# A state-space layer with a gated MLP on one core: new orders of work, two residual buffers, a last part by token halves, and another lead-in

**Profile.** How to read it: one execution, slowest core, us unless ns; L and a number is a source line. 1 busy time by engine, 2 the same in 40 slices (tenths; PEclk the granted TensorE clock), 3 DMA queues, 4 the chain that set the end, 5 groups by cost and what they waited for, 6 DMA issues and landing times.

```text
span 1962.9 us, 40142 instructions
## 1 busy us (share of the span) xinstructions
PE 1777.8 (91%) x15616; PEld 1205.0 (61%) x15616; DVE 1705.2 (87%) x1924; ACT 1665.8 (85%) x2899; POOL 1496.4 (76%) x848
## 2 busy tenths in 40 slices
PE   4769999999999998999989999998999989898987
PEld 2446665666656575666666656576666666566664
DVE  4799898989989899898989999899998989989852
ACT  5798889898898979889898888989888898988941
POOL 2787977778797877977777797877878777798830
PEclk8899999999999999999999999999999999999998
DMA  6030121211112120131212012121111212021000
GB/s 193 3 109 1 3 108 14 98 24 51 69 4 98 25 97 24 4 117 4 97 25 95 25 3 97 25 97 24 45 76 3 97 25 97 24 64 46 1 23 11
DMA packets 171036, 100.54 MB, mean 51 GB/s; under 512 B 139344, under 2 KB 157008, under 8 KB 162656
## 3 DMA queue, kind: packets, MB, share of 16 engines
q1 hardware_dynamic: 170848, 97.98, 17.3%
HBM read 88.52 MB, written 9.44 MB: 50 GB/s over the span
## 4 chain that ended last, share of the span: by engine, by line
PE 38%; DVE 24%; ACT 18%; issue 10%; POOL 5%; DMA 5%; ACTq 0%; DVEq 0%; SPq 0%; POOLq 0%
PE ring L865 14%; DVE h L702 12%; PE tp L844 10%; PE ring L953 7%; ACT decay L526 5%; ACT hT L533 5%; DVE acc L723 5%; POOL drive L407 4%; PE yb L858 4%; ACT res L592 3%; DMA res<-in_x 3%; DVE dt L731 2%; DMA out<-res 2%; ACT xi L544 1%; ACT dt L580 1%
## 5 line engine op out<-in xcount | busy, mean ns | idle before, releaser
L407 POOL TENSOR_TENSOR drive<-dtu,b_all 128x1024 f32<-128x1024 f32 x512 | 1218.9, 2407 | 58.7 <-DVE h L702 55.8
L526 ACT ACTIVATE decay<-dt,a_neg 128x512 f32<-128x512 f32 x1024 | 700.9, 706 | 78.6 <-DVE h L702 72.9
L844 PE MATMUL tp<-ident,h 128*128 128x128 f32 x4096 | 589.5, 280 | 127.1 <-ACT hT L533 101.5
L844 PEld LDWEIGHTS tp<-ident,h 128*128 128x128 f32 x4096 | 459.5, 142 | 379.2 <-ACT hT L533 159.8
L702 DVE TENSOR_TENSOR_SCAN h<-decay,h,drive 128x512 f32<-128x512 f32 x512 | 627.2, 1270 | 46.9 <-ACT decay L526 39.0
L533 ACT ACTIVATE hT<-tp 128x512 f32<-128x512 f32 x1024 | 584.9, 604 | 91.8 <-PE tp L844 90.8
L702 DVE TENSOR_TENSOR_SCAN h<-decay,drive 128x512 f32<-128x512 f32 x512 | 597.3, 1210 | 60.5 <-ACT decay L526 46.7
L858 PE MATMUL yb<-hT,diag_c 128*32 128x128 f32 x8192 | 278.5, 279 | 0.0
L865 PE MATMUL ring<-xt,w_in 128*128 128x512 f32 x512 | 247.3, 607 | 11.4 <-DMA w_in<-in_W_inT 6.4
L858 PEld LDWEIGHTS yb<-hT,diag_c 128*32 128x32 f32 x8192 | 212.8, 111 | 46.1 <-issue 40.5
L865 PE MATMUL ring<-xt,w_g 128*128 128x512 f32 x384 | 184.1, 603 | 2.2 <-DVE xi L757 1.4
(11 more groups left out here) (67 smaller groups left out, 1527.9 us busy)
## 6 DMA issues: line engine op xcount, KB each, us to landing
b_all<-bc_scratch SPq DMA_DIRECT2D x64, 1024.0 KB, 9.1
xt<-in_xT SPq DMA_DIRECT2D x16, 512.0 KB, 4.8
res<-in_x SPq DMA_DIRECT2D x16, 512.0 KB, 4.0
out<-res SPq DMA_DIRECT2D x16, 512.0 KB, 2.9
c_col<-bc_scratch SPq DMA_DIRECT2D x256, 2.0 KB, 2.5
w_in<-in_W_inT SPq DMA_DIRECT2D x2, 512.0 KB, 5.1
bc_scratch<-dbl SPq DMA_DIRECT2D x16, 64.0 KB, 1.6
w_g<-in_w_gT SPq DMA_DIRECT2D x1, 768.0 KB, 7.5
```

The costliest lines, as they stand in the source:

```text
L407: tt(drive[:, j % 4, :, :], src, b_all[:, n:n + 2, :], ALU.mult).then_inc(g_dr, 1)
L526: act(decay[decay_slot(k.parity, i)][:, :], dt[:, cb, :], ACT.Exp, scale=a_neg[:, cb, n:n + 1]).then_inc(a_da, 1)
L844: last = nc.tensor.transpose(tp[g % 2][:, b * P:(b + 1) * P], h[:, h_slot(k.parity, q), t0:t0 + TS, :].rearrange("p t s -> p (t s)"), iden ...
```

**Starting point.**

| what | value |
|---|---|
| time, median of 3 runs | 1962.93 us (1960.35 to 1966.26) |
| the profiled execution, its own time | 1964.99 us |
| its span in the trace | 1962.9 us |
| granted clock of TensorE, mean | 0.982 |
| PE busy | 1777.8 us (91%) |
| DVE busy | 1705.2 us (87%) |
| ACT busy | 1665.8 us (85%) |
| POOL busy | 1496.4 us (76%) |
| longest lines on the chain that ended last | PE ring L865 14%, DVE h L702 12%, PE tp L844 10%, issue 10% |
| DMA on that chain | 5% |

**Computes.**

```python
xz = jnp.einsum('bld,ed->ble', x, W_in)
xi, z = jnp.split(xz, 2, axis=-1)
...
u = silu(xc + conv_b)
dbl = jnp.einsum('blc,ec->ble', u, W_xproj)
dt = jax.nn.softplus(jnp.einsum('blr,cr->blc', dbl[..., :DT_RANK], W_dt) + b_dt)
...
def step(h, inp):
    dt_t, B_t, C_t, u_t = inp
    dA = jnp.exp(dt_t[:, :, None] * A)
    h = h * dA + (dt_t * u_t)[:, :, None] * B_t[:, None, :]
    y = jnp.einsum('bcs,bs->bc', h, C_t)
    return (h, y)
...
y = jnp.swapaxes(ys, 0, 1) + u * D_skip
y = y * silu(z)
return jnp.einsum('blc,dc->bld', y, W_out)
...
h = jax.nn.silu(gate) * up
return jnp.einsum('bsh,dh->bsd', h, wd)
...
x = _layernorm(x + _L0_attn_ref(...), axis=-1)
x = _layernorm(x + _L0_ffn_ref(...), axis=-1)
```

**Modification.**

- All tables of the steady chunks are new, and the last chunk gets tables of its own (`PE_LAST`, `ACT_LAST`, `DVE_LAST`, `POOL_LAST`). The order in the two banks is now what the tables give.
- `res` has two buffers, by the parity of the chunk, so a residual is loaded ahead of the store of the chunk before.
- Behind the last scan the tail of the last chunk is done by halves of 256 tokens, over five banks (the two of the ring and the three of the decays). Three quarters of the output projection are issued before the last block of `yg` is there, the first norm is done for each half, `gate` and `up` for each half in pairs of blocks, `down` and the second norm for each 128 tokens. VectorE does the normalising there, and the store is in three pieces.
- In the lead-in `w_in` comes in smaller pieces, both table sets of ScalarE are loaded ahead, TensorE runs five products of zeros, and clamp, softplus and `dt*u` of the first chunk are done for one block of 128 channels at a time, the first `dt*u` on VectorE.

The diff, cut to its core:

```diff
-    (0, 1): [("sum", 14)], (0, 2): [("xi", 0)], (0, 3): [("xi", 1)], (1, 1): [("xi", 2)], (1, 2): [("sum", 15)],
-    (1, 3): [("z", 0)], (2, 1): [("xi", 3), ("turn", 3)], (2, 3): [("sum", 0), ("z", 1), ("out", 0)],
-    (3, 1): [("sum", 1)], (3, 3): [("z", 2)], (4, 1): [("z", 3)], (4, 2): [("out", 1)], (4, 3): [("sum", 2)],
...
+    (0, 1): [("xi", 0), ("xi", 1), ("sum", 14)], (0, 3): [("xi", 2)],
+    (1, 0): [("sum", 15), ("xi", 3), ("z", 0)], (1, 2): [("turn", 3)], (2, 3): [("z", 1), ("sum", 0)],
+    (3, 0): [("z", 2)], (3, 2): [("z", 3)], (4, 0): [("sum", 1)], (4, 1): [("sum", 2)], (4, 3): [("out", 0)],
+    (5, 0): [("out", 1)], (5, 2): [("sum", 3), ("xproj", 0)], (6, 0): [("dt", 0), ("turn", 0)],
...
-    (0, -1): [("clamp", 1)], (0, 3): [("max", 1)], (2, 1): [("conv", 0, 0), ("conv", 0, 1), ("skip", 3)],
-    (4, 2): [("r1", 0), ("conv", 1, 0)],
-    (4, 3): [("conv", 1, 1), ("conv", 2, 0), ("conv", 2, 1), ("conv", 3, 0), ("conv", 3, 1)],
-    (5, 0): [("r1", 1)], (6, 0): [("skip", 0)], (8, 0): [("gs", 0)], (8, 3): [("gs", 1)], (9, 0): [("gs", 2)],
...
+    (0, -1): [("clamp", 1)], (0, 3): [("max", 1)], (2, 2): [("conv", 0, 0), ("conv", 0, 1)],
+    (3, 1): [("skip", 3)],
+    (5, 0): [("conv", 1, 0), ("conv", 1, 1), ("conv", 2, 0), ("conv", 2, 1), ("conv", 3, 0), ("r1", 0), ("conv", 3, 1)],
+    (5, 2): [("r1", 1)], (6, 1): [("skip", 0)], (7, 3): [("gs", 0)], (8, 1): [("hid", 0), ("gs", 1)],
...
+PE_END = [
+    ("end_out", 0, 1), ("end_T", 60), ("end_T", 61), ("end_out", 0, 2), ("end_T", 62), ("end_T", 63),
+    ("end_out", 1, 0), ("end_out", 1, 1), ("end_sum", 14), ("end_sum", 15), ("end_out", 1, 2), ("end_turn",),
+    ("end_out", 0, 3), ("end_out", 1, 3), ("end_x1T", 0), ("end_gate", 0, 0), ("end_up", 0, 0), ("end_gate", 1, 0),
+    ("end_up", 1, 0), ("end_gate", 2, 0), ("end_up", 2, 0), ("end_x1T", 1), ("end_gate", 0, 1), ("end_up", 0, 1),
+    ("end_gate", 1, 1), ("end_up", 1, 1), ("end_gate", 2, 1), ("end_up", 2, 1), ("end_down", 0), ("end_down", 1),
+    ("end_down", 2), ("end_down", 3),
+]
...
+DVE_END = [
+    ("end_skip",), ("end_gy", 0), ("end_r1", 0), ("end_r1", 1), ("end_gs", 0, 0), ("end_gs", 1, 0),
+    ("end_hid", 0, 0), ("end_hid", 1, 0), ("end_gs", 2, 0), ("end_hid", 2, 0), ("end_gs", 0, 1), ("end_gs", 1, 1),
+    ("end_hid", 0, 1), ("end_gs", 2, 1), ("end_hid", 1, 1), ("end_hid", 2, 1), ("end_r2", 0), ("end_r2", 1),
+    ("end_r2", 2), ("end_r2", 3),
+]
...
-DENSE = [
-    ("xi", 0), ("xi", 1), ("xi", 2), ("z", 0), ("xi", 3), ("turn", 3), ("z", 1), ("out", 0), ("z", 2), ("z", 3),
-    ("out", 1), ("xproj", 0), ("turn", 0), ("x1T", 0), ("x1T", 1), ("dt", 0), ("dt", 1), ("gate", 0), ("dt", 2),
-    ("dt", 3), ("gate", 1), ("gate", 2), ("up", 0), ("up", 1), ("up", 2), ("gate", 3), ("turn", 1), ("gate", 4),
-    ("up", 3), ("up", 4), ("gate", 5), ("up", 5), ("turn", 2), ("down", 0), ("down", 1), ("pass", 0),
-]
...
-        res = sb("res", [P, TB, DM])
+        res = sb("res", [P, 2, TB, DM])
...
+        end_banks = [ring[len(order) % RING], ring[(len(order) + 1) % RING]] + decay
+
+        end_order = [("out", 0), ("out", 1), ("turn", CB - 1), ("x1T", 0)]
+        for s in range(2):
+            if s == 1:
+                end_order.append(("x1T", 1))
+            for p in range(HB // 2):
+                end_order += [("gate", p, s), ("up", p, s)]
+        end_order += [("down", tb) for tb in range(TB)]
+        end_place = {product: n for n, product in enumerate(end_order)}
...
             def load_res(k):
-                wait(eng, st_out, k.count(16, 0))
-                eng.dma_start(res[:, :, :],
+                wait(eng, st_out, k.count(16, -16))
+                eng.dma_start(res[:, k.parity, :, :],
                               x[bass.ds(k.tokens(), T), :].rearrange("(a p) d -> p a d", p=P))\
                    .then_inc(l_res, 16)
 
             def chunk(k, tail, head, more, late=True):
+                if tail:
+                    load_res(k + -1)
                 if late:
                     store(k + -2)
-                if tail:
-                    load_res(k + -1)
                 if head:
...
+            for part, done in ((slice(0, P), l_in[0]), (slice(P, DI), l_in[1]), (slice(DI, 2 * DI), l_w)):
+                eng.dma_start(w_in[:, :, part], W_inT[:, part].rearrange("(a p) n -> p a n", p=P)).then_inc(done, 16)
...
+                if first and j == 4:
+                    eng.wait_ge(v_dt, 1)
+                    tt(dtu[:, 1, :], dt[:, 1, :], u[:, 0, 1, :], ALU.mult).then_inc(f_dtu, 1)
+                if first and j in (0, 8):
+                    eng.wait_ge(f_dtu, j // 8 + 1)
...
-            dt_times_u(k0, 0)
+            nc.gpsimd.memset(spare_f[:, :], 0.0).then_inc(g_dtu, 1)
...
+            nc.scalar.preload_act_table_set(SILU_SET)
             eng.wait_ge(l_cv, 16 * len(conv_loads))
             for cb in range(CB):
                 copy_xi(k0, cb)
             for cb in range(CB):
                 silu_u(k0, cb)
+            nc.scalar.preload_act_table_set(EXP_LN_SET)
             copy_dbl(k0)
-            nc.scalar.preload_act_table_set(EXP_LN_SET)
             eng.wait_ge(l_w, ALL_LOADED)
             act(a_neg[:, :, :], a_neg[:, :, :], ACT.Exp).then_inc(a_set, 1)
-            for cb in range(CB):
-                add_bias(k0, cb)
-            softplus_log(k0, 0)
+            add_bias(k0, 0)
+            add_bias(k0, 1)
+            for cb, (mn, e, ln) in enumerate(((f_mn, f_e, f_ln), (v_mn, a_e, a_ln))):
+                eng.wait_ge(mn, 1)
+                act(dt[:, cb, :], dt[:, cb, :], ACT.Exp).then_inc(e, 1)
+                eng.wait_ge(e, 1)
+                act(dt[:, cb, :], dt[:, cb, :], ACT.Ln, bias=1.0).then_inc(ln, 1)
             eng.wait_ge(v_set, SETUP_V)
-            decay_step(k0, 0)
-            decay_step(k0, 1)
+            decay_step(k0, 0, True)
+            add_bias(k0, 2)
+            decay_step(k0, 1, True)
+            add_bias(k0, 3)
...
-            clamp(k0, 0)
-            softplus_max(k0, 0)
+            for cb, done in enumerate((f_mn, v_mn)):
+                eng.wait_ge(a_xb, cb + 1)
+                ts(dt[:, cb, :], acc[:, cb, :], 40.0, None, ALU.min).then_inc(done, 1)
+            for cb, (ln, done) in enumerate(((f_ln, f_dt), (a_ln, v_dt))):
+                eng.wait_ge(ln, 1)
+                tt(dt[:, cb, :], acc[:, cb, :], dt[:, cb, :], ALU.max).then_inc(done, 1)
+                if cb == 0:
+                    eng.wait_ge(done, 1)
+                    tt(dtu[:, cb, :], dt[:, cb, :], u[:, 0, cb, :], ALU.mult).then_inc(f_dtu, 1)
...
+            def end_norm(k, norm, blocks, done):
+
+                first, last = blocks[0], blocks[-1] + 1
+                for tb in blocks:
+                    nc.vector.bn_stats(stats[:, norm, tb, :], res[:, k.parity, tb, :]).then_inc(e_stat, 1)
+                count = TB * norm + last
+                wait(eng, (a_x1, a_o)[norm], k.count(4, 0))
+                eng.wait_ge(e_stat, count)
+                for tb in blocks:
+                    nc.vector.bn_aggr(mv[:, norm, tb, :], stats[:, norm, tb, :]).then_inc(e_sum, 1)
+                eng.wait_ge(e_sum, count)
+                step = 3 + first if norm else 1 + first // 2
+                ts(var[:, norm, first:last], mv[:, norm, first:last, 1], EPS, None, ALU.add).then_inc(e_var, 1)
+                eng.wait_ge(e_std, step)
+                stt(shift[:, norm, first:last], mv[:, norm, first:last, 0], -1.0, rstd[:, norm, first:last],
+                    ALU.mult, ALU.mult).then_inc(e_n, 1)
+                eng.wait_ge(e_n, step)
+                for tb in blocks:
+                    op = ts(res[:, k.parity, tb, :], res[:, k.parity, tb, :], rstd[:, norm, tb:tb + 1],
+                            shift[:, norm, tb:tb + 1], ALU.mult, ALU.add)
+                op.then_inc(done, 1)
+
+            def end_r1(k, s):
+                eng.wait_ge(p_out, k.count(2, s + 1))
+                if s == 0:
+                    eng.wait_ge(l_res, k.count(16, 16))
+                two = res[:, k.parity, 2 * s:2 * s + 2, :]
+                tt(two, end_bank(s)[:, :].rearrange("p (a d) -> p a d", a=2), two, ALU.add).then_inc(v_r1, 1)
+                eng.wait_ge(v_r1, k.count(2, s + 1))
+                end_norm(k, 0, (2 * s, 2 * s + 1), e_x1)
...
+            def end_r2(k, tb):
+                eng.wait_ge(e_down, tb + 1)
+                block = res[:, k.parity, tb, :]
+                tt(block, end_bank(end_place["down", tb])[:, 0:DM], block, ALU.add).then_inc(v_r2, 1)
+                eng.wait_ge(v_r2, k.count(2, tb + 1))
+                end_norm(k, 1, (tb,), e_o)
...
+            def end_out(k, i, c):
+                if c == 0:
+                    room(len(order) + i)
+                if c < CB - 1:
+                    wait(eng, g_y, k.count(4, c + 1))
+                else:
+                    eng.wait_ge(e_gy, 1)
+                for half in range(2):
+                    tb = 2 * i + half
```

(210 more changed lines are left out.)

410 lines of the change are left out of this document (232 added, 178 removed), and 52 rows, old and new, of tables (ACT_LAST, ACT_SIDE).

**After the run.** Faster: a run takes 3.7% less time than it did.

| | before | after |
|---|---|---|
| time, median | 1964.15 us | 1890.32 us |
| lowest and highest run | 1960.35 and 1966.26 | 1889.77 and 1891.66 |
| span of the profiled execution | 1962.9 us | 1889.7 us |
| PE busy | 1777.8 us | 1763.2 us |
| granted clock, mean | 0.982 | 0.984 |

The ratio is 0.9627, with a 95% interval of 0.9611 to 0.9642: 73 us faster, where 36 us were forecast.

What follows compares the result with a forecast made beforehand. The prediction saw different limits in three places, with TensorE setting the pace from gate on and busy about 113 of 120 us in steady chunks. It summed 14 + 5 + 3 + 14 = 36 us, from 1963 to 1927 us, range 1905 to 1946.

Steps and rivals of the forecast that it cites:

- 1 us for each of 14 chunks: Steady chunks: of about 7 us TensorE idle time a chunk, 1 us saved in each, 14 us, with as much doubt.
- the change takes away no work: Steady chunks: TensorE is busy 112.69 and 113.33 of 120 us, and the change removes none of its work.
- The residual: Steady chunks: its store and load stood on the chain of waits, but most of what they feed can wait.
- Behind the last scan: After the last scan: gate 10 us earlier and 4 us more saved from there on, together 14 us.
- the load that came late: After the last scan: the first residual add waits 7.24 us, at last for a load that stood behind a store.
- The last chunk: Last chunk, with no head to share with: its own order of work saves 3 us.
- The lead-in: Before the steady work: convolutions 3 us forward and block-wise work a few us more, but only 5 us counted.
- the brake: Lead-in: the diagonals wait for small transfers, which gain only the first part, so 5 us was counted.
- The small first piece of `w_in`: Lead-in: smaller pieces, with tables loaded ahead and warm first products, should bring the convolutions 3 us forward.

**Why the prediction was wrong: the steady chunks gained 62.5 us and not 14.**

**The main cause.** The kernel runs 73 us shorter (1964.15 to 1890.32 us), and 62.5 us of that are in the 14 steady chunks, 116.87 to 112.41 us each. The new orders of work brought 49.6 us of it: the new kernel with the four tables of the steady chunks put back, and nothing else, has chunks of 115.95 us and takes 1936.37 us. They do so mostly by keeping TensorE from waiting. A steady chunk is TensorE's busy time plus its idle time, and over the 14 chunks these went from 109.9 + 7.0 us to 108.4 + 4.0 us. In the kernel before, TensorE waited in quads 5 and 6 for states and `y` that ScalarE had still to copy behind its silu block (waits of 1.27, 1.05 and 0.98 us in one chunk); in the new kernel two output products of 3.62 us each run beside that block. In the ninth chunk TensorE's idle time in quads 4 to 6 went from 4.1 to 0.5 us. ScalarE is the full engine in that stretch with either order, busy 27.2 of 28.1 us before and 25.9 of 26.2 us after; the new order gives TensorE work there that does not wait for ScalarE.

**The step that failed: "1 us for each of 14 chunks".** The prediction read 7 us of idle time a chunk off the windows of 120 us, and took 1 us as what a new order may get back. It was 4.46 us: 3.0 us of idle time and 1.5 us of busy time. Of the 62.5 us, the orders account for 49.6 us, 3.54 us a chunk. The direction was right, the term was less than a quarter of its size. No row bore out the 1 us. What the windows did show is that TensorE had the most to do of all engines (113 of 120 us). Taken by chunks, VectorE's and ScalarE's busy times (106.3 and 103.7 us) stay below TensorE's 109.9, so that no engine's amount of work held a chunk above some 110 us, which leaves room for up to 7 us a chunk. Windows as long as a chunk could not show where the idle time lay: the timeline has it as a few waits of 1.0 to 1.5 us and some shorter ones, more than half of it in quads 4 to 6.

**A part not foreseen: the busy time fell as well.** The prediction said that the change takes away no work, and the number of products is the same. But behind the waits of quads 5 and 6 the granted clock dropped in five of the 14 steady chunks before. View of windows of the kernel before, in one of them (columns: busy PE, PEld, DVE, ACT, POOL, granted clock, DMA share, GB/s):

```profile
...
898.17:900.20 2.03, 1.11 (x8) 0.83 (x8) 2.03 (x4) 2.03 (x5) 1.95 (x4) 1.00 0.13 32
900.20:902.20 2.00, 1.46 (x16) 1.10 (x20) 1.36 (x2) 2.00 (x5) 2.00 (x2) 0.69 0.23 6
902.20:904.20 2.00, 2.00 (x32) 1.55 (x25) 1.42 (x2) 2.00 (x4) 2.00 (x2) 0.50 0.43 3
...
```

TensorE was busy 1.11 of 2.03 us, and then its clock went to 0.50, the lower of its two levels (1.2 GHz), for some 3 us. That chunk has 111.1 us of busy time and takes 118.1 us; the chunks of the same half of a row without a drop have 109.8 to 109.9 us and take 116.9 to 117.4, but for the first steady chunk (110.9 and 117.5). From 158 us to the end of the last steady chunk, at 1728 us, the new kernel's clock does not drop once. The five drops account for 6.9 us of busy time, 0.5 us a chunk (each against the mean of the same half without one, the first steady chunk left out); the cause of the other 1.0 us of the 1.5 stays open. Where the clock falls, this agrees in kind with the Trainium skill, "TensorE: Matmul & The Clock Gate", section "Part 1: The HAM clock gate", which has a gate set the clock to half or full by how busy TensorE has been recently.

**The residual: right with the new orders, not with the old ones.** The prediction said that the residual's store and load stood on the chain but that most of what they feed can wait. The kernel before with two residual buffers and nothing else takes 1954.83 us, where the kernel before took 1966.09 us beside it: 11 us less, 0.75 us in each steady chunk. With the new orders the same buffers bring nothing: with the load behind the store again the new kernel takes 1890.57 us and not 1890.32. The chain of the kernel before gave DMA 5% of the span (some 98 us), and what fell away with two buffers was a wait of 0.74 us or less in each of the chunks looked at.

**Behind the last scan: right, a little too small.** Forecast were gate 10 us earlier and 4 us behind it, 14 us. Measured: gate 13.42 us earlier, 3.91 us less between gate and the last store, and 1.14 us less behind the last store, which has 128 tokens and not 512; 18.5 us in all. One reason given, the load that came late, was worth next to nothing: in the kernel before with two buffers alone, where the load had long landed, the add still waited 6.91 us, for the output product, and this part took 75.1 us, no less than the 74.6 us before. The wait of 7.24 us ahead of the add was for the most part the output product's work.

**The last chunk: wrong way.** 3 us less were forecast, it takes 3.8 us more (101.0 to 104.8). Some of the work from behind the last scan now stands ahead of it, which the 3 us left out; that it is the cause of the 3.8 us is not shown. This chunk and the part behind it together are 14.7 us shorter where 17 were forecast.

**The lead-in: wrong way.** 5 us less were forecast. The first scan starts 7.7 us earlier, but the second chunk's first scan starts 3.9 us later (151.1 to 155.1). The prediction had named the brake, the small transfers of the C columns: GpSimd waits for them until 47.90 us, where it was 50.90, so only 3.0 of the 7.7 us arrive there. What it did not see is that the new tables also hold for the first chunk, which has no tail of a chunk before it, and fit it worse: with the old steady tables in it the same kernel starts its second chunk at 149.3 us, 5.8 us earlier. The small first piece of `w_in` did not help either, as the products of zeros kept TensorE until 7.57 us; the convolutions start 2.2 us earlier, at 10.77.

**What stays open.** Which entries of the tables do it. Cutting the orders in two gave no answer by parts: with the old orders in quads 0 to 6 alone the chunk takes 114.43 us, with the new ones there alone 118.52 us, worse than old throughout (115.95) or new throughout (112.41). With the old orders in quads 0 to 3 alone it takes 123.07 us, with a wait of 7.50 us that only arises where the two orders meet. The gain was seen in full only with the whole order; how much such places cost in the first two kernels is not known.

**What to carry to other kernels.**

Where one engine is busy 94% of a steady stage and the work is static, its idle time in that stage is the first measure of what a new order can win: here 7.0 us, of which 3.0 us went. Cut the stage into stretches, look at each wait there, such as the three of about 1 us behind one block of ScalarE, and size the gain by them; let the range reach to the whole idle time. Orders of engines that hand buffers to each other belong together. With two banks in turn, a product and the step that empties its bank must move together: one moved without the other left TensorE waiting 7.50 us a chunk, and the first seven quads of the better order, put ahead of the rest of the old one, were slower than the old order by 2.6 us a chunk. Put a table made for the steady stage beside the first and the last one separately: here it cost 5.8 us in the first chunk.

**What the runs showed of the hardware.**

In the five chunks of the kernel before the clock dropped behind waits of 2.0 us and less; in the view above TensorE was still busy 1.11 of 2.03 us. It also drops behind a long one. In the new kernel with the old orders in quads 0 to 3 TensorE waits 7.50 us, and four matmuls of 128x512 that take 1.88 us elsewhere take 3.78 us behind it, at a granted clock of 0.50 (view of windows of that kernel; columns as above):

```profile
...
1043.09:1051.19 8.10, 0.60 (x6) 0.36 (x4) 7.93 (x11) 2.48 (x5) 2.42 (x2) 0.83 0.00 0
1051.19:1054.76 3.57, 3.57 (x4) 1.41 (x5) 3.49 (x9) 0.00 (x0) 1.05 (x3) 0.50 0.01 2
...
```

The same VectorE instruction takes up to 3.7 times as long beside GpSimd's drives. The clamp of `dt` (128x1024) at the edge of a chunk took 2.44 us before, with GpSimd in a drive for most of it, and 0.66 us after, with nothing but a job of 128x4 elements there; timeline of DVE before, then after:

```profile
...
1084.91 2.44 DVE L731 TENSOR_SCALAR dt<-acc 128x1024 f32<-128x1024 f32 x1
...
```

```profile
...
1054.49 0.66 DVE L875 TENSOR_SCALAR dt<-acc 128x1024 f32<-128x1024 f32 x1
...
```

A convolution step of 128x512 takes 0.75 us in the lead-in, with GpSimd idle, and 2.62 to 2.73 us in the new kernel's first chunk, where three of them stand beside the drives. By the Trainium skill, "SBUF — State Buffer", section "SBUF: two separate sides", VectorE and GpSimd share a pair of ports that one instruction holds for its whole time, while the other engine waits; on VectorE's side this holds for an instruction in a two-port mode or with two inputs in SBUF. These rows agree in kind: the longer instruction is longer by 1.8 to 2.0 us, under the 2.4 us of one drive. An order that puts such steps into a pause of GpSimd takes that time off VectorE: for the same work VectorE is busy 104.1 us a steady chunk with the old orders in quads 0 to 6 alone, and 108.4 us with the new ones there alone. What this is worth in the kernel's time was not measured by itself.
